# Warming products behind the power, an earlier variance step, 32 selection products for 64, and the last tiles finished on VectorE

### What does this kernel compute?

```python
# layer 0: group norm, 8-head attention over 1024 tokens, projection, group norm, residual
x   = group_norm(x) * gn1_scale + gn1_offset
qkv = einsum('nchw,oc->nohw', x, w_qkv) + b_qkv
att = softmax(q * d**-0.25 @ (k * d**-0.25).T); y = att @ v
x   = x + group_norm(einsum('nchw,oc->nohw', y, w_out) + b_out)
# layer 1: t are the 1024 tokens
h = rmsnorm(layernorm(t)) * g
Q, K = phi(h @ wq.T / 8), phi(h @ wk.T / 8)          # phi = max(elu, -0.99) + 1
KV, K_sum = sum(K * v, over tokens), sum(K, over tokens)
Z = einsum('bhsd,bhd->bhs', Q, K_sum)                # one number per head and token
t = t + (Q * KV / (Z + 1e-6)) @ wo.T
y = layernorm(t) @ (sign(w - mean(w)) * mean(abs(w))) + bias
t = t + round(clip(y, -1, 1) * 7) / 7
```

### What does the change do?

- After the six warming products there are two more, issued once the first power is done.
- The epsilon step on the variance goes ahead of the low half of the first query weights; the low half of the first key weights goes behind the coefficients of channel blocks 0 and 1. The offset of each channel block is made in one instruction, not two, and the blocks are released one by one. The first products take the channel blocks in the order 0, 1, 3, 2.
- The high and the low half of 1/Z stand in one array of 16 bits, at different partitions, and one selection product adds both: 32 products in place of 64. VectorE has one more step for this in each half of the tokens. The constants `sel`, `kmask` and `zeps` have rows for it.
- Token tile 6 gets its residual from VectorE and not from GpSimd. VectorE rounds all of tile 7 first, then adds the residual of tile 6, and then finishes the two halves of tile 7.

```diff
-F_SHARED = 7
+F_SHARED = 6
-X_ORDER = [0, 3, 1, 2]
+X_ORDER = [0, 1, 3, 2]
...
-                    sp.wait_ge(f_ok, 2)
+                    sp.wait_ge(f_ok, 1 if tt == F_SHARED else 3)
...
-            warm(6, 6, xl).then_inc(warm_done, 1)
+            warm(6, 6, xl)
+            pe.wait_ge(g1_pow, 1)
+            warm(2, 6, xl).then_inc(warm_done, 1)
...
-                        pe.matmul(dst, sel[:, u, q, :], zrh[hf], start=True, stop=False)
-                        ins = pe.matmul(dst, sel[:, u, q, :], zrl[hf], start=False, stop=True)
+                        ins = pe.matmul(dst, sel[:, u, q, :], zrc[hf], start=True, stop=True)
...
+            act.wait_ge(g1_ab, 2)
             affine(xh[:, 1, :], xn[:, 1, :], gm[:, 4, 1:2], bias=gm[:, 5, 1:2]).then_inc(xh_a, 1)
...
+            gn_eps(gm, 0, CT, 7, 1, g1_var, g1_pow_in)
             step(ins)
             w0_lo(0)
-            gn_eps(gm, 0, CT, 7, 1, g1_var, g1_pow_in)
-            w0_lo(1)
             for i, a in enumerate((0, 2)):
                 step(gn_scale(gm, a, a + 2, G1S, i + 1, g1_pow))
-                step(vec.tensor_tensor(gm[:, 6, a:a + 2], gm[:, 0, a:a + 2], gm[:, 4, a:a + 2], ALU.mult))
-                vec.tensor_tensor(gm[:, 5, a:a + 2], gm[:, 6, a:a + 2], colv[:, G1O + a:G1O + a + 2], ALU.add).then_inc(g1_ab, 1)
-            dve.wait_ge(g1_ab, 2)
+                for c in (a, a + 1):
+                    vec.scalar_tensor_tensor(out=gm[:, 5, c:c + 1], in0=gm[:, 0, c:c + 1], scalar=gm[:, 4, c:c + 1],
+                                             in1=colv[:, G1O + c:G1O + c + 1], op0=ALU.mult, op1=ALU.add).then_inc(g1_ab, 1)
+                if a == 0:
+                    w0_lo(1)
+            dve.wait_ge(g1_ab, CT)
...
-                step(vec.tensor_scalar(zrh[hf], zr, WS * WS, None, ALU.mult))
-                vec.scalar_tensor_tensor(out=zrl[hf], in0=zr, scalar=WS * WS, in1=zrh[hf], op0=ALU.mult,
-                                         op1=ALU.subtract).then_inc(zr_ok, 1)
+                step(vec.tensor_scalar(zrh, zr, WS * WS, None, ALU.mult))
+                step(vec.tensor_scalar(zrs, zrh, zeps[:, 2:3], None, ALU.mult))
+                vec.scalar_tensor_tensor(out=zrc[hf], in0=zr, scalar=zeps[:, 1:2], in1=zrs, op0=ALU.mult,
+                                         op1=ALU.add).then_inc(zr_ok, 1)
...
-            def F(tt):
+            def F_round(tt):
...
-                    if tt < F_SHARED:
-                        vec.tensor_scalar(f, f, 7.0, ROUND, ALU.min, ALU.add).then_inc(f1_ok, 1)
-                    else:
-                        step(vec.tensor_scalar(f, f, 7.0, ROUND, ALU.min, ALU.add))
-                        step(vec.tensor_scalar(f, f, ROUND - 7.0, -ROUND, ALU.max, ALU.add))
-                        vec.scalar_tensor_tensor(out=f, in0=f, scalar=1.0 / 7.0, in1=t_tok[:, tt, part],
-                                                 op0=ALU.mult, op1=ALU.add).then_inc(f_ok, 1)
+                    vec.tensor_scalar(f, f, 7.0, ROUND, ALU.min, ALU.add).then_inc(f1_ok, 1)
+
+            def F_last():
+                for n, part in enumerate(F_PARTS[TT - 1]):
+                    f = fo[:, TT - 1, part]
+                    dve.wait_ge(f1_ok, TT + n)
+                    step(vec.tensor_scalar(f, f, ROUND - 7.0, -ROUND, ALU.max, ALU.add))
+                    vec.scalar_tensor_tensor(out=f, in0=f, scalar=1.0 / 7.0, in1=t_tok[:, TT - 1, part],
+                                             op0=ALU.mult, op1=ALU.add).then_inc(f_ok, 1)
...
             for tt in range(2, TT):
-                F(tt)
+                F_round(tt)
+            dve.wait_ge(f2_ok, F_SHARED + 1)
+            vec.tensor_tensor(fo[:, F_SHARED, :], fo[:, F_SHARED, :], t_tok[:, F_SHARED, :], ALU.add).then_inc(f_ok, 1)
+            F_last()
```

More of the change, by code:

```diff
@@ L123, in build @@
         sel = sb("sel", [P, 4, CT, P], F16)
-        zeps = sb("zeps", [P, 1])
+        zeps = sb("zeps", [P, 3])
         colv = sb("colv", [P, NCOLS])
@@ L214, in build @@
         zq, zr = RP[:, z0:z0 + ZB], RP[:, z0 + ZB:z0 + 2 * ZB]
-        zrh = [f16v(RP, z0 + 2 * ZB + f * ZB // 2, ZB) for f in range(HF)]
-        zrl = [f16v(RP, z0 + 3 * ZB + f * ZB // 2, ZB) for f in range(HF)]
+        zrh, zrs = f16v(RP, z0 + 2 * ZB, ZB), f16v(RP, z0 + 2 * ZB + ZB // 2, ZB)
+        zrc = [f16v(RP, z0 + 3 * ZB + f * ZB // 2, ZB) for f in range(HF)]
         PS = ctx.enter_context(nc.psum_tensor("PS", [P, 8, 512], F32))
@@ L1047, in _ @@
                 cT_hi(i, zTh, zT_mm, zT_hi)
-            for tt in range(1, F_SHARED):
+            for tt in range(1, F_SHARED + 1):
                 f_over7(tt)
@@ L1560, in _ @@
             GZ(0)
-            F(0)
-            F(1)
+            F_round(0)
+            F_round(1)
             for i in range(4, 8):
@@ L1598 @@
         for u in range(4):
-            sel[32 * u + head, u, q, half * D:(half + 1) * D] = 1
-        kmask[half * D:(half + 1) * D, q, head] = 1
-    zeps = np.ones((P, 1), f)
+            sel[[32 * u + head, 32 * u + H + head], u, q, half * D:(half + 1) * D] = 1
+        kmask[half * D:(half + 1) * D, q, [head, H + head]] = 1
+    zeps = np.ones((P, 3), f)
+    zeps[:, 1] = 0
     for u in range(4):
-        zeps[32 * u:32 * u + H] = WS * 1e-6 / T
+        zeps[32 * u:32 * u + 2 * H, 0] = WS * 1e-6 / T
+        zeps[32 * u + H:32 * u + 2 * H, 1:] = WS * WS, -1
     xT = np.ascontiguousarray(a["x"].reshape(N_CORES, T, CT, P).transpose(0, 3, 2, 1))
```

### Where does the old version spend its time?

One profiled execution on the slowest core, in us unless ns is written; L12 is line 12 of the kernel. 1 busy time (PEld: TensorE's weight loads), 2 busy tenths in 40 slices (PEclk: granted clock), 3 DMA queues, 4 the chain that ended last, 5 costly groups with the idle time before them and its releaser, 6 DMA issues.

```text
span 343.2 us, 7267 instructions; the slowest of 8 cores (339.9 to 343.2 us)
## 1 busy us (share of the span) xinstructions
PE 318.2 (93%) x2942; PEld 168.4 (49%) x2942; DVE 260.8 (76%) x464; ACT 228.4 (67%) x354; POOL 166.2 (48%) x117
## 2 busy tenths in 40 slices
PE   0379999999999999999999999999999999999991
PEld 0124343344345555555555776654465545465541
DVE  2667787787668888788888887626867979889796
ACT  1079976577789999999999999800783432322272
POOL 2064331563768877787887666600194100221254
PEclk9989999999999999999999999999999999999997
DMA  7994495002001221313031100000000000000024
GB/s 155 295 343 149 83 346 124 2 0 62 2 0 36 59 52 45 71 27 87 9 69 27 33 3 3 4 0 0 2 0 2 1 0 2 31 2 0 2 93 153
DMA packets 8305, 20.36 MB, mean 59 GB/s; under 512 B 1616, under 2 KB 2000, under 8 KB 7632
## 3 DMA queue, kind: packets, MB, share of 16 engines
q1 hardware_dynamic: 8272, 19.90, 20.8%
HBM read 11.49 MB, written 2.10 MB: 40 GB/s over the span
## 4 chain that ended last, share of the span: by engine, by line
PE 80%; DVE 7%; ACT 5%; DMA 3%; issue 2%; SPq 1%; POOL 0%; POOLq 0%; DVEq 0%
PE PS L337 9%; PE PS L339 8%; PE PS L338 8%; PE PS L478 6%; PE PS L479 6%; PE PS L416 6%; PE PS L512 5%; PE PS L612 4%; PE PS L607 4%; PE PS L608 4%; PE PS L514 4%; PE PS L516 4%; PE PS L399 4%; DMA RP<-in_w_pairs 3%; ACT RP L900 3%
## 5 line engine op out<-in xcount | busy, mean ns | idle before, releaser
L1101 POOL TENSOR_TENSOR RP<-RP 128x768 f16<-128x768 f32 (+1 forms) x64 | 96.0, 1500 | 32.8 <-ACT RP L900 21.2
L900 ACT ACTIVATE RP<-PS 128x1024 f16<-128x1024 f32 (+3 forms) x128 | 98.2, 821 | 2.4 <-PE PS L479 0.9
L1234 DVE TENSOR_REDUCE mx<-PS 128x2 f32<-128x1024 f32 x64 | 77.5, 1219 | 5.7 <-PE PS L416 5.6
L512 PE MATMUL PS<-V,RP 128*128 128x65 f16 x512 | 54.4, 194 | 0.0
L514 PE MATMUL PS<-V,RP 128*128 128x64 f16 x512 | 54.0, 195 | 0.0
L516 PE MATMUL PS<-V,RP 128*128 128x65 f16 x512 | 53.8, 192 | 0.0
L512 PEld LDWEIGHTS PS<-V,RP 128*128 128x128 f16 x512 | 47.0, 96 | 12.4 <-issue 9.3
L478 PE MATMUL PS<-R 128*128 128x512 f16 x128 | 48.5, 379 | 0.4 <-DVE RP L1284 0.4
L514 PEld LDWEIGHTS PS<-V,RP 128*128 128x128 f16 x512 | 47.5, 97 | 2.3
L479 PE MATMUL PS<-R 65*128 65x512 f16 x128 | 48.7, 380 | 0.0
L516 PEld LDWEIGHTS PS<-V,RP 128*128 128x128 f16 x512 | 47.6, 99 | 0.0
(11 more groups left out here) (205 smaller groups left out, 661.1 us busy)
## 6 DMA issues: line engine op xcount, KB each, us to landing
R<-R SPq DMA_DIRECT2D x48, 128.0 KB, 2.4
R<-in_w SPq DMA_DIRECT2D x1, 2048.0 KB, 12.9
out<-R SPq DMA_DIRECT2D x8, 256.0 KB, 2.0
xn<-in_xT SPq DMA_DIRECT2D x3, 512.0 KB, 7.6
RP<-in_w_pairs SPq DMA_DIRECT2D x3, 512.0 KB, 13.9
RP<-in_w_v SPq DMA_DIRECT2D x1, 1024.0 KB, 13.4
R<-in_w_ffn SPq DMA_DIRECT2D x1, 1024.0 KB, 18.3
R<-in_w_out SPq DMA_DIRECT2D x1, 1024.0 KB, 18.9
```

Source lines behind the costliest of these rows:

```text
L512: pe.matmul(dst, Ph[:, g % 3, a], V[:, kt, h * VW:h * VW + YW], start=(kt == 0 and q == 0), stop=False, skip_group_check=True)
L900: return nc.scalar.activation(dst, src, ACT.Exp, bias=LNPS, scale=0.125 / (WS * WS))
L1101: nc.gpsimd.tensor_tensor(Pl[:, g % 3, a], P32[:, g % 2, a], Ph[:, g % 3, a], ALU.subtract).then_inc(plo_p, 1)
L1234: vec.tensor_reduce(mx[:, j % 2, hf, :, tt], PS[:, mx_bank(x):mx_bank(x) + 2, :], AX.X, ALU.max).then_inc(mx_red, 1)
```

### What were the times without the change?

| | before |
|---|---|
| time, median of 3 | 345.2 us (343.06 to 366.29) |
| profiled execution, its own time | 345.43 us |
| its span, slowest core (core 6) | 343.2 us |
| spans of the cores | 339.9 to 343.2 us |
| granted clock of TensorE, mean by core | 0.988 to 0.997 |
| busy: TensorE, VectorE, ScalarE, GpSimd | 93%, 76%, 67%, 48% |
| chain that ended last | TensorE 80%, VectorE 7%, ScalarE 5%, DMA 3% |

### Did it help?

The kernel now needs 0.8% less time.

| | before | after |
|---|---|---|
| time, median of 11 | 345.19 us (343.06 to 366.95) | 342.08 us (341.75 to 380.42) |
| profiled execution, its own time | 345.43 us | 342.21 us |
| its span, slowest core | 343.2 us (core 6) | 340.1 us (core 7) |
| median of the eight cores' spans | 340.35 us | 338.95 us |

The ratio of the undisturbed executions is 0.992, with a 95% interval of 0.9901 to 0.9939: about 2.8 us, or 0.8%, faster. In some executions (the two slowest after, and all of the last two runs of the experiments) some cores show a lower granted clock and take some 20 us longer, so only undisturbed executions or cores are compared, without the three near 366 us before.

The account below looks back on a forecast made before the run. TensorE, 80% of the chain that ended last, was taken to bound the kernel. Savings of 1.0 + 1.8 + 0.4 = 3.2 us off 345.2 gave 342.0 us, range 339.0 to 345.0 (8 times in 10).

Parts of the forecast that it names:

- The start, forecast 1.0 us: Before the first products: with the epsilon step ahead of the weight split, x's high half starts earlier, saving 1.0 us.
- 1.3 and let 1.0 pass: High half of x starts about 1.3 us earlier; block 2 gains about 0.6, ScalarE passes on about 1.0 us.
- that clock as a possibility: At the first real products: the warming products may spare some of the half clock (0.51); no saving counted.
- The selection, forecast 1.8 us: Selection products on TensorE: sixteen fewer in each half save 0.9 us twice, 1.8 us in all.
- VectorE's extra step hides behind other products: In both halves of the selection: VectorE's added step, about 0.3 us, hides behind other products.
- The end, forecast 0.4 us: VectorE's last tiles: less GpSimd work shrinks slow operations, tile 6's addition costs about 0.6 us; net 0.4 us saved.
- The way to be slower: VectorE's added steps hold TensorE at second selection and end, and first products stall: 347 us; over 2% slower: 0.03.
- a stall of the first products at low clock: At the start: the new order lets the first products stall at low clock, part of a 347 us outcome.

Follow-up runs that it names:

- the last two runs of the experiments: On chip B, the whole change again, 364.52 us, and the whole change with the second weight split behind both normalisations of x, 364.86 us; before, 366.5 us.

### Why was the prediction right in its sum and wrong in its terms?

The forecast was 342.0 us, 3.2 us less than before; measured were 342.08 us, 3.1 us less by the medians and 2.8 us by the undisturbed executions. The direction and the time hold. The terms do not: two of them were off by much more than the sum, and that they cancelled was luck.

**The main cause.** More than half of what the metric gained is the start of one core: of 3.1 us between the profiled executions, 1.4 came on the median core and 1.7 on the distance from it to the slowest. Before, VectorE's epsilon step, which adds epsilon to the variance ahead of the power, stood in line behind a split of the first weights. On the core whose weights landed late it was made 2.42 us after the variance product, on the seven others 0.66 or 0.67 us after it; then TensorE was idle for 2.53 us and made its first real products at the level of 1.2 GHz. With the new order of the start alone, measured on another chip, the slowest core became 1.24 us faster and the median core did not move; 45 of 264 core spans had stood more than 1.5 us above the median before, and none of 80 with it. In a later series, on a different chip from that one, it was 14 of 54 before and none of 46 with the whole change.

**The start, forecast 1.0 us.** That the epsilon step waits behind the weight split and that its move brings the power forward was right. The term was mis-sized: between the slowest cores of the two executions the start gave 2.57 us. Up to the first high half it was 1.91 us, where the forecast had 1.3 and let 1.0 pass. The forecast left the weights as late as on the slowest core before (1.07 us after the variance product); in the execution after no core had them more than 0.30 us behind it. The wait for late weights is shorter and not gone, since the first split still stands ahead of the coefficients: with the whole change and the second split moved behind the normalisations, a core with weights 0.87 us behind made its first high half 2.66 us after the variance product, against 2.44 or 2.45 us with weights in time, and 4.36 us on the slowest core before. Behind the first high half it was another 0.66 us, because the clock no longer fell: the low clock had cost the slowest core about 1.2 us (13.04 against 11.85), and the new order costs every core 0.53 us there (12.38 against 11.85). The forecast had named that clock as a possibility and put it at nothing. And on a typical core the start cost 0.38 us, because the second weight split now stands ahead of the normalisations of x (3.64 us from the variance product to the first normalisation, 3.26 before). The step that failed is the reading of one core's row as the kernel's: the page shows the slowest core, and the 1.78 us of idle VectorE stood on that core alone, so the gain there is one that seven cores do not have.

**The selection, forecast 1.8 us.** This term was mis-sized, and measured 0.95 us on every core, with the whole change and alone. The products left out were counted rightly (0.89 us in each half). "VectorE's extra step hides behind other products" was the step that failed: the step lengthens VectorE's own chain by 0.33 us up to the second product for Z and by 0.34 us up to the second half of Y; TensorE comes sooner to both and loses 0.3 and 0.4 us there, and 0.1 us at the last product of the low half of Y.

**The end, forecast 0.4 us.** 0.60 us on every core, with the whole change and alone. The mechanism was right, and the term was a little small: VectorE's last instructions no longer run beside GpSimd (0.43 us in place of 1.37), and the added 0.68 us costs less than that.

**The way to be slower** that the forecast named did exist in part, since VectorE does order TensorE in both places, but it took back only 0.84 us of the selection's 1.79. The other part, a stall of the first products at low clock, came as a wait of 0.53 us for a high half (seen with the new order of the start alone), and the products behind it stood 0.22 us apart and not 0.43.

### What carries over to other kernels?

When the metric is the slowest of several cores, compare the cores before pricing a row of the slowest one: a late landmark on one core is a gain of its own, and it appears in the metric in full and in the median core not at all. Let no short step on the critical path stand in an in-order stream behind an instruction that waits for a DMA, even if that DMA is usually early. And a saving on the engine with the longest chain is worth only what the next engine's chain leaves of it: follow the engine that feeds the next two waits and see whether it moves as well.

### What was not expected of the hardware?

The landing of the same weight transfer, counted from each core's own start, varied by more than 3 us between cores of one execution (ScalarE's first work on it began between 13.39 and 16.54 us before), and in each of three profiles on another chip in which the epsilon step still stood behind the weights, three of eight cores made it over 1.2 us after the variance product.

An idle stretch of TensorE ahead of the first real products did not decide alone whether they ran at the lower level: with the start untouched, 16 products took 5.61 us after 1.18 us of idle time and 3.98 us after 1.39 us. In the first case the warming products and the first ten real ones stood 0.38 to 0.43 us apart, the spacing seen at a granted clock of 0.51, so the clock had not risen when the idle time began; the six warming products took 2.72 us there, and 2.64 in the second case, where the last of them was already shorter. The granted clock of the profile is no help in the first case: it reads 1.00 over both stretches. The spacing of the products (0.43 or 0.22 us at 512 columns) is the surer sign.
